# A Mamba layer and an FP4 feed-forward on eight cores: four of sixteen state drives formed by VectorE from broadcast rows of B

## The diff under test

States 0, 4, 8 and 12 no longer go through TensorE. Rows of B are written to DRAM with those of C, and four of them are spread over the partitions by transfers into an SBUF tile, `b_rows`. VectorE multiplies u (128 x 2 x 512, SBUF) by the row and writes the product into the pair of PSUM banks that the scans read: for state 0 before the first state is formed, for the others after the second scan two states ahead. For the other twelve states ScalarE scales all four tiles; `V_SCALED` is empty and `scale_first_u` is gone.

```
--- before.py
+++ after.py
@@ -70,7 +70,7 @@
 DT_X = {5: 1, 12: 2, 19: 3}
 AT_TURN_W = (21,)
 AT_TURN_U = 20
-AT_FIRST_DRIVE = 21
+
 
 
 AT_QUANT = (2, 7, 10, 13)
@@ -90,7 +90,9 @@
 LAST_ADDED = (NS - 1, 0)
 N_DRIVE = 3
 TURN_EARLY = 2
-V_SCALED = (5, 7, 9, 11, 13, 15)
+V_SCALED = ()
+DIRECT = (0, 4, 8, 12)
+TURNED = tuple(s for s in range(NS) if s not in DIRECT)
 LOOK = 2
 LAG = 2
 
@@ -115,7 +117,7 @@
 PACK_FIRST = PACK["W_x"][0]
 
 
-def mamba_ffn_program(nc, x_pre, x_seg, x_rows, pack, w_in_d, w_out_d, w_ffn, c_stage, out):
+def mamba_ffn_program(nc, x_pre, x_seg, x_rows, pack, w_in_d, w_out_d, w_ffn, bc_stage, out):
     ctx = ExitStack()
     with ctx:
         def sb(name, shape, dt=F32):
@@ -170,6 +172,7 @@
         b_tokens = sb("b_tokens", [P, TT, NS])
         u_tokens = sb("u_tokens", [P, TT, NH, P])
         u_scaled = sb("u_scaled", [P, 2, TT, NH, P])
+        b_rows = sb("b_rows", [P, len(DIRECT), T])
         y_gated = sb("y_gated", [P, NH, T])
 
 
@@ -242,7 +245,7 @@
         def turned_u(tile):
             return u_bank[:, tile % 2 * NH * P:(tile % 2 + 1) * NH * P]
 
-        turned_banks = [b_bank[2:4], d_bank, b_bank[0:2]]
+        turned_banks = [row_banks[:, 2:4], d_banks, row_banks[:, 0:2]]
         own_u_bank = wide(kd_banks, 0)
         z_bank = (sum_bank, u_bank)
 
@@ -321,6 +324,8 @@
         u_kept = sem("u_kept")
         u_scaled_ready = sem("u_scaled_ready")
         u_last_scaled = sem("u_last_scaled")
+        direct_ready = sem("direct_ready")
+        b_row_loaded = [sem(f"b_row_loaded{k}") for k in range(len(DIRECT))]
         drive_turned = sem("drive_turned")
         c_staged = sem("c_staged")
         c_loaded = [sem(f"c_loaded{i}") for i in range(N_CROW)]
@@ -371,14 +376,16 @@
             sp.dma_start(x_res[:, :, :], x_rows.rearrange("(t p) d -> p t d", p=P)).then_inc(res_loaded, 16)
             sp.wait_ge(bc_kept, SEG + 1)
             for tile in range(TT):
-                sp.dma_start(c_stage[:, tile * P:(tile + 1) * P],
-                             bc_cols[tile * 2 * NS + NS:(tile + 1) * 2 * NS, :]).then_inc(c_staged, 16)
+                sp.dma_start(bc_stage[:, tile * P:(tile + 1) * P],
+                             bc_cols[tile * 2 * NS:(tile + 1) * 2 * NS, :]).then_inc(c_staged, 16)
             sp.wait_ge(c_staged, 16 * TT)
+            for k, s in enumerate(DIRECT):
+                sp.dma_start(b_rows[:, k], bc_stage[s:s + 1, :].broadcast_to([P, T])).then_inc(b_row_loaded[k], 16)
             sp.wait_ge(u_ready, N_PRE)
             for s in range(NS):
                 if s >= N_CROW:
                     sp.wait_ge(prod_ready, NH * (s - N_CROW + 1))
-                sp.dma_start(c_row_at(s), c_stage[s:s + 1, :].broadcast_to([P, T])).then_inc(c_loaded[s % N_CROW], 16)
+                sp.dma_start(c_row_at(s), bc_stage[NS + s:NS + s + 1, :].broadcast_to([P, T])).then_inc(c_loaded[s % N_CROW], 16)
             for (lo, hi), last_norm in zip(GROUPS, normed[1]):
                 sp.wait_ge(last_norm, hi - lo)
                 sp.dma_start(out[lo * P:hi * P, :].rearrange("(t p) d -> p t d", p=P),
@@ -549,21 +556,20 @@
 
             def turn_drive(s):
 
-                if s == 0:
+                k = TURNED.index(s)
+                pe.wait_ge(u_scaled_ready, k + 1)
+                if k == 0:
                     pe.wait_ge(w_ready, 2 * N_UNITS)
-                    pe.wait_ge(u_last_scaled, 2)
-                else:
-                    pe.wait_ge(u_scaled_ready, s)
                 if s in V_SCALED:
-                    pe.wait_ge(u_last_scaled, V_SCALED.index(s) + 3)
+                    pe.wait_ge(u_last_scaled, V_SCALED.index(s) + 1)
                 if s == 1:
                     pe.wait_ge(h0_step, 1)
                 for half in range(NH):
                     if s >= N_DRIVE:
                         pe.wait_ge(h_ready, NH * (s - N_DRIVE) + half + 1)
                     for tile in range(TT):
-                        last = turn(turned_banks[s % N_DRIVE][half][:, tile * P:(tile + 1) * P],
-                                    u_scaled[:, s % 2, tile, half], ident)
+                        last = turn(turned_banks[s % N_DRIVE][:, half, tile * P:(tile + 1) * P],
+                                    u_scaled[:, k % 2, tile, half], ident)
                     last.then_inc(drive_turned, 1)
 
             def skip(half):
@@ -664,14 +670,13 @@
             sum_up(N_UNITS - 2)
             skip(0)
             sum_up(N_UNITS - 1)
-            turn_drive(0)
             turn_drive(1)
             skip(1)
             for s in range(NS):
                 if s >= LAG:
                     for half in range(NH):
                         add(s - LAG, half)
-                if s + LOOK < NS:
+                if s + LOOK in TURNED:
                     turn_drive(s + LOOK)
             for s in range(NS - LAG, NS):
                 for half in range(NH):
@@ -825,11 +830,12 @@
 
             def scale_u(s):
 
+                k = TURNED.index(s)
                 act.wait_ge(b_kept, 1)
-                if s >= 2:
-                    act.wait_ge(drive_turned, NH * (s - 1))
+                if k >= 2:
+                    act.wait_ge(drive_turned, NH * (k - 1))
                 for tile in range(TT - (s in V_SCALED)):
-                    last = fn(u_scaled[:, s % 2, tile], u_tokens[:, tile], ACT.Copy, scale=b_tokens[:, tile, s:s + 1])
+                    last = fn(u_scaled[:, k % 2, tile], u_tokens[:, tile], ACT.Copy, scale=b_tokens[:, tile, s:s + 1])
                 last.then_inc(u_scaled_ready, 1)
 
             def norm_apply(g, which):
@@ -873,7 +879,7 @@
             for s in range(1, NS):
                 seg_step(s)
                 if s == 1: scale_u(2)
-                if s + TURN_EARLY < NS: scale_u(s + TURN_EARLY)
+                if s + TURN_EARLY in TURNED: scale_u(s + TURN_EARLY)
             nc.scalar.preload_act_table_set("silu_and_others")
             silu_of_z()
             norm_apply(0, 0)
@@ -1063,23 +1069,31 @@
                 if s >= N_H:
                     vec.wait_ge(prod_ready, NH * (s - N_H) + half + 1)
                 vec.wait_ge(own_w_ready, NH * s + half + 1)
-                vec.wait_ge(drive_turned, NH * s + half + 1)
-                w, drive = weight_at(s, half), turned_banks[s % N_DRIVE][half]
+                if s in DIRECT:
+                    vec.wait_ge(direct_ready, DIRECT.index(s) + 1)
+                else:
+                    vec.wait_ge(drive_turned, NH * TURNED.index(s) + half + 1)
+                w, drive = weight_at(s, half), turned_banks[s % N_DRIVE][:, half]
                 V.tensor_tensor_scan(h_at(s, half), w, drive,
                                      h0[:, half, s:s + 1], ALU.mult, ALU.add).then_inc(h_ready, 1)
 
-            def scale_first_u(tiles):
-
-                vec.wait_ge(u_kept, 1)
-                vec.wait_ge(b_kept, 1)
-                for tile in tiles:
-                    last = V.tensor_scalar(u_scaled[:, 0, tile], u_tokens[:, tile], b_tokens[:, tile, 0:1], None, ALU.mult)
-                last.then_inc(u_last_scaled, 1)
+            def direct_drive(s):
+
+                k = DIRECT.index(s)
+                vec.wait_ge(b_row_loaded[k], 16)
+                if s == 0:
+                    vec.wait_ge(u_ready, SEG + 1)
+                    vec.wait_ge(w_ready, 2 * N_UNITS)
+                else:
+                    vec.wait_ge(h_ready, NH * (s - N_DRIVE + 1))
+                V.tensor_tensor(turned_banks[s % N_DRIVE], u[:, :, tokens(SEG)],
+                                b_rows[:, k].unsqueeze(1).broadcast_to([P, NH, T]), ALU.mult).then_inc(direct_ready, 1)
 
             def scale_last_u(s):
 
-                vec.wait_ge(drive_turned, NH * (s - 1))
-                V.tensor_scalar(u_scaled[:, s % 2, TT - 1], u_tokens[:, TT - 1], b_tokens[:, TT - 1, s:s + 1], None,
+                k = TURNED.index(s)
+                vec.wait_ge(drive_turned, NH * (k - 1))
+                V.tensor_scalar(u_scaled[:, k % 2, TT - 1], u_tokens[:, TT - 1], b_tokens[:, TT - 1, s:s + 1], None,
                                 ALU.mult).then_inc(u_last_scaled, 1)
 
             def weigh_h(s, half):
@@ -1183,7 +1197,6 @@
                     clamp(LOGITS[n])
                     keep_bc(LOGITS[n])
                 if n % (2 * NH) == 0: keep_u_side(n // (2 * NH))
-                if n == AT_FIRST_DRIVE: scale_first_u((0, 1))
                 weigh(n)
                 if n in PROJECT: later_taps(*PROJECT[n])
                 if n in LOGITS:
@@ -1193,14 +1206,15 @@
                     for half in range(NH):
                         softplus(c, half)
                         if c < SEG: run_lag(c, half)
-                if n == AT_FIRST_DRIVE: scale_first_u((2, 3))
-
-
+
+
+            direct_drive(0)
             first_state()
             for s in range(NS):
                 scan_step(s, 0)
                 if s + TURN_EARLY in V_SCALED: scale_last_u(s + TURN_EARLY)
                 scan_step(s, 1)
```

(5 more changed lines are left out.)

## The program it belongs to

```
xz = x @ W_in;  x_branch, z = split(xz)
xc = silu(causal_conv4(x_branch) + conv_b)          # 256 channels
B, C, r = split(xc @ W_x);  dt = softplus(r + dt_bias)
for t:  h[d,s] = h[d,s] * exp(dt[d] * A[d,s]) + (dt[d] * xc[d]) * B[s]     # 16 states s
        y[d]   = sum_s h[d,s] * C[s]
x = layernorm(x + (y + xc * D) * silu(z) @ W_out)
x = layernorm(x + fp4_linear(silu(fp4_linear(x, w_gate)) * fp4_linear(x, w_up), w_down))
```

## Baseline

| | before |
|---|---|
| median of 3 runs (lowest to highest) | 186.44 us (186.42 to 186.91) |
| profiled execution, its own time | 185.79 us |
| its span, slowest core (all cores) | 183.8 us (182.3 to 183.8) |
| busy: TensorE matmul, VectorE, ScalarE, GpSimd | 164.6, 145.7, 133.0, 121.8 us |
| first scan of the own tokens starts, last one ends | 112.13 us, 153.05 us |
| 32 scans of 128x512 on VectorE | 1.25 us each |
| 31 products by C on GpSimd (L1284), mean of one, idle before them | 1.28 us, 5.3 us in all |
| 54 scalings of u tiles on ScalarE (L832), mean of one | 0.493 us |
| 16 transfers of a C row, 256 KB each, issue to landing | 4.5 us |

### Profiler output for the unedited kernel

One profiled execution on the slowest core, in us unless ns is written; L12 is line 12 of the kernel. 1 busy time (PEld: TensorE's weight loads), 2 busy tenths in 40 slices (PEclk: granted clock), 3 DMA queues, 4 the chain that ended last, 5 costly groups with the idle time before them and its releaser, 6 DMA issues. The chain is left out here.

```text
span 183.8 us, 2685 instructions; the slowest of 8 cores (182.3 to 183.8 us)
## 1 busy us (share of the span) xinstructions
PE 164.6 (90%) x910; PEld 73.4 (40%) x910; DVE 145.7 (79%) x223; ACT 133.0 (72%) x208; POOL 121.8 (66%) x112
## 2 busy tenths in 40 slices
PE   7899989979999899779779999899999996979991
PEld 2433333322341332231324326546665551734670
DVE  0397998499989399938396768999999998989953
ACT  2039796996769988549896989999999990244340
POOL 3204799529995727996129772999998994573263
PEclk9999999999999999999999999999999999999998
DMA  3493000000000000000007100367677580000001
GB/s 43 135 242 107 0 0 4 0 0 2 4 2 0 0 0 4 2 0 4 0 7 114 57 0 4 45 102 95 109 107 91 100 96 6 4 0 0 0 0 57
DMA packets 4844, 7.07 MB, mean 38 GB/s; under 512 B 672, under 2 KB 2272, under 8 KB 4832
## 3 DMA queue, kind: packets, MB, share of 16 engines
q1 hardware_dynamic: 4544, 6.67, 21.1%
q10 hardware_dynamic: 288, 0.25, 0.4%
HBM read 6.62 MB, written 0.29 MB: 38 GB/s over the span
## 5 line engine op out<-in xcount | busy, mean ns | idle before, releaser
L1268 POOL TENSOR_TENSOR weight<-weight,u_side 128x512 f32<-128x512 f32 (+1 forms) x24 | 43.5, 1823 | 22.2 <-ACT weight L776 12.6
L776 ACT ACTIVATE weight<-row_banks 128x1024 f32<-128x1024 f32 x48 | 46.6, 1023 | 9.5 <-PE row_banks L508 9.3
L1284 POOL TENSOR_TENSOR dt<-lag,xc 128x512 f32<-128x512 f32 x31 | 38.7, 1280 | 5.3 <-DVE lag L1068 4.7
L1048 DVE TENSOR_TENSOR weight<-weight,kd_banks 128x1536 f32<-128x1536 f32 (+1 forms) x24 | 35.2, 1480 | 4.0 <-ACT weight L776 4.0
L508 PE MATMUL row_banks<-a_diag,lag 32*128 32x512 f32 x192 | 35.8, 639 | 1.2 <-ACT weight L776 1.2
L580 PE MATMUL kd_banks<-dt,packed 128*128 128x512 f32 x62 | 29.0, 594 | 1.0 <-DVE dt L1090 1.0
L523 PE MATMUL kd_banks<-weight,b_sides 128*32 128x512 f32 x192 | 25.4, 603 | 3.1 <-POOL weight L1268 2.6
L1068 DVE TENSOR_TENSOR_SCAN lag<-weight,h,row_banks 128x512 f32<-128x512 f32 x22 | 26.7, 1255 | 0.0
L832 ACT ACTIVATE u_scaled<-u_tokens,b_tokens 128x256 f32<-128x256 f32 x54 | 22.9, 493 | 0.0
L823 ACT ACTIVATE weight<-dt,a_neg 128x512 f32<-128x512 f32 x32 | 21.1, 710 | 0.0
L975 DVE SCALAR_TENSOR_TENSOR xc<-kd_banks,packed,xc 128x512 f32<-128x512 f32 x24 | 17.9, 750 | 2.1 <-ACT xc L735 1.5
(11 more groups left out here) (152 smaller groups left out, 232.7 us busy)
## 6 DMA issues: line engine op xcount, KB each, us to landing
xc<-c_stage SPq DMA_DIRECT2D x16, 256.0 KB, 4.5
gate<-in_w_ffn SPq DMA_DIRECT2D x1, 560.0 KB, 5.7
pre_t<-in_x_pre SPq DMA_DIRECT2D x1, 512.0 KB, 7.7
pre_t<-in_x_pre SPq DMA_DIRECT2D x1, 257.5 KB, 5.2
seg_t<-in_x_seg SPq DMA_DIRECT2D x1, 257.5 KB, 5.8
x_res<-in_x_rows SPq DMA_DIRECT2D x1, 256.0 KB, 7.8
out<-out_rows SPq DMA_DIRECT2D x4, 64.0 KB, 1.6
w_in<-in_w_in ACTq DMA_DIRECT2D x1, 128.0 KB, 2.6
```

The lines of the kernel that those rows point to most:

```text
L776: fn(weight[:, 2 * (n % N_RING) + two], row_banks[:, 2 * two:2 * two + 2].rearrange("p b t -> p (b t)"), ACT.Exp).then_inc(w_ready, 1)
L1048: V.tensor_tensor(w, w, by, ALU.mult).then_inc(v_weighted, 1)
L1268: G.tensor_tensor(w, w, by, ALU.mult).then_inc(p_weighted, 1)
L1284: G.tensor_tensor(prod_at(s, half), h_at(s, half), c_row_at(s), ALU.mult).then_inc(prod_ready, 1)
```

## On the chip

Run time went up by 1.3%.

| | before | after |
|---|---|---|
| median (lowest to highest) | 186.43 us (186.07 to 186.98) | 188.91 us (187.74 to 190.01) |
| ratio to the kernel before, 95% interval | | 1.0127 (1.009 to 1.0165) |
| measured a second time | 185.76 us | 187.90 us, 1.0112 (1.0088 to 1.0137) |
| profiled execution, its span on the slowest core | 183.8 us | 188.0 us |
| spans of all cores in it | 182.3 to 183.8 us | 185.1 to 188.0 us |

One of the six runs after the change took 200.5 us, with a granted clock of 0.82 to 0.85 on four cores; the median of 188.91 us counts it (without it the median is 188.30 us), the ratio and the range beside the median leave it out. By the two ratios the change made the kernel 1.1 to 1.3% slower, 2.1 to 2.4 us.

A forecast was written before the change was run, and what follows sets the result against it. The prediction took VectorE, without idle time in the stage of own tokens, as the bound: three drives add 6.3 us, less 3.2 us for scalings removed, 3.1 us more, giving 189.4 us, range 186.8 to 190.9.

The forecast's parts named there:

- VectorE sets the end of the stage: Stage of the kernel's own tokens: VectorE's scans have no idle time ahead; GpSimd's products, 31 of 1.28 us, only follow.
- lighter work for ScalarE (48 scalings where there were 54) and TensorE: 48 tiles instead of 54, 12 states turned instead of 16: no gain while VectorE has no idle time.
- What is taken away and what an undisturbed drive costs: On VectorE: six scalings of u removed save about 3.2 us; three undisturbed drives between scans cost 3.4 us, giving no change.
- The first drive, ahead of state 0: The first added product fits into the 1.57 us that VectorE waits before it transposes the sums.
- A drive beside GpSimd takes 2.1 to 2.2 us: Between scans, each of three VectorE drives takes about 2.1 to 2.2 us beside GpSimd's products; three add 6.3 us.
- one 512-element product that took 1.26 us beside GpSimd: An SBUF by SBUF product took 1.26 us instead of some 0.68; 0.72 us of overlap cost almost 0.6 us.
- I add nothing for the transfers: Transfers of B rows are early and C rows are wanted later than before, so nothing was added.

## Review

### Why the kernel became slower, and where the prediction was right and where not

**Main cause.** The change puts three drives (VectorE's products of u by a row of B, 128x1024, both operands in SBUF) between scans, beside GpSimd's products by C. In these traces such a drive and a GpSimd product that reads SBUF do not work at the same time. When a drive starts, it first waits for the GpSimd product that is running; then, as a rule, GpSimd's next one waits for the drive. In the changed kernel's profiled execution the drives between scans took 1.29 to 2.21 us on seven cores (1.75 to 1.84 us on core 5) instead of 1.20, and on each core two to four of GpSimd's products of 1.27 us were drawn out, to 2.25 to 2.29 us at most. With the drive's first operand read from PSUM instead, and all else left, the drives between scans took 1.20 to 1.22 us, no GpSimd product took over 1.31 us, and the kernel took 186.04 us against 186.09 us before the change (ratio 1.0004, 0.9993 to 1.0015). With the drives left as they are and GpSimd's products cut to 8 of 512 columns, the drives between scans took 1.20 to 1.22 us. The change itself costs 1.1 to 1.3%.

The Trainium skill states this in "SBUF — State Buffer", section "Who interferes with whom": a VectorE instruction with two SBUF inputs contends with a GpSimd instruction that reads SBUF, and whoever issues first has the shared ports for its whole instruction. The traces agree: about 0.7 us of waiting and 1.1 us of work in a drive of 1.84 us, and a GpSimd product of 8 columns stretched from 0.20 to 1.03 us. One drive does not follow that order: on core 7 it started at 141.69 us, and two GpSimd products that started later, at 142.06 and 143.30 us, went ahead of it.

**VectorE sets the end of the stage: right on the slowest core, not on all.** The scans have no idle time ahead of them on any core after the change, and lighter work for ScalarE (48 scalings where there were 54) and TensorE gave nothing. But on five of eight cores GpSimd ended last: behind the last scan VectorE waited 1.23 us for GpSimd's last product, where on the other cores it waited 0.62 us for TensorE.

**What is taken away and what an undisturbed drive costs: right in size, but the two are not alike.** The prediction set six scalings of u, on VectorE, at 3.2 us against three drives at 1.15 us from start to start. With the drives undisturbed (operand in PSUM, rows of C in time) they cost 1.12 us each and the kernel took 185.96 us, 0.1% less than before the change: the two sums cancel. What the prediction overlooked is that the 3.2 us were mostly waiting of the same kind. On core 7 of the kernel before, two scalings and a GpSimd product (two views of the timeline):

```profile
130.26 0.32 DVE L1082 TENSOR_SCALAR u_scaled<-u_tokens,b_tokens 128x256 f32<-128x256 f32 x1
...
140.54 1.28 DVE L1082 TENSOR_SCALAR u_scaled<-u_tokens,b_tokens 128x256 f32<-128x256 f32 x1
...
140.39 1.28 POOL L1284 TENSOR_TENSOR dt<-lag,xc 128x512 f32<-128x512 f32 x1
```

The first started where one GpSimd product gave way to the next and took 0.32 us, with 0.24 us to the next scan. The second started 0.15 us into a GpSimd product and ended 0.15 us behind it, after 1.28 us. The usual scaling, 0.58 us long, also ended 0.15 us behind the GpSimd product that was running when it started. Six undisturbed scalings would be 6 x 0.24 = 1.4 us, an estimate from that row, so more than half of the 3.2 us was already spent waiting for GpSimd. The first drive, ahead of state 0, fitted into VectorE's wait for TensorE as forecast; it took 1.45 us and the wait that remained was 0.18 us.

**A drive beside GpSimd takes 2.1 to 2.2 us: the right mechanism, priced too high on most cores.** The prediction read it from one 512-element product that took 1.26 us beside GpSimd, and then let a drive wait for a whole GpSimd product of 1.25 us. But a drive usually waits only for what is left of the product already running, and gets its turn before the next: 0.7 us in the case followed above in the changed kernel. With GpSimd's products cut to 8 columns, that 512-element operation took 0.69 us, so its reading as 0.68 us of work was sound. Three drives cost 1.75 + 1.67 + 1.69 = 5.1 us from start to start on core 5, where 6.3 us had been forecast; less the 3.2 us of the scalings that is 1.9 us, and from the first scan to the product behind the last one it took 42.85 us there, 1.84 us more than the 41.01 us of the slowest core before. The forecast was 3.1 us more. Over seven cores the three drives cost 4.1 to 5.6 us, and single ones did reach the forecast (2.21 us on core 2); on the slowest core they cost 7.4 us, because of the one long drive described below.

**What the other side pays: missed.** That GpSimd is held up too, by 1.0 us for each drive, wasn't counted. GpSimd had little slack, 31 products of 1.28 us in some 40 us. With the rows of C sent in time it still kept up: it had to wait 0.20 us for VectorE again after each drive. With late rows it ended last on five of eight cores.

**"I add nothing for the transfers": wrong in the changed kernel, though right for the transfers by themselves.** The prediction's reason was that the rows of C would be wanted later. Four rows of B queued ahead of them, and GpSimd's first product, waiting for its row, started 1.6 to 3.1 us behind the first scan over the cores, where it had been some 1.42 us on every core. Adding the same transfers to the kernel before left its median as it was (186.08 us, ratio 1.0003, 0.9984 to 1.0022). Together with the waits of the drives they do seem to cost: with the rows of C sent first the changed kernel took 187.26 us (ratio 1.0069, 1.0047 to 1.0091), without that 187.90 us on another chip (1.0112, 1.0088 to 1.0137). So 1.2 to 1.3 us of the loss is there with every row of C in time, and the best estimate for what the late rows add to it is 0.8 us (1.0112 less 1.0069, of 186 us); the intervals touch, so this share is likely and not shown. With the rows in time the three drives took 1.65 to 1.80 us on all cores. With late rows, in the second measurement, they took from 1.21 to 2.29 us: where in GpSimd's product a drive starts differs from core to core, and the slowest core counts.

**The spread between runs.** The first measurement had runs from 187.74 to 190.01 us. In the slowest, one core alone, with a span of 188.0 us where the seven others had 185.1 to 186.6, had one long drive. The timeline of that core, core 7, in the changed kernel shows it (two views, VectorE and GpSimd):

```profile
141.69 3.99 DVE L1089 TENSOR_TENSOR row_banks<-u,b_rows 128x1024 f32<-128x1024 f32 x1
...
140.84 3.76 POOL L1298 TENSOR_TENSOR dt<-lag,xc 128x512 f32<-128x512 f32 x3
```

GpSimd ran three products one behind the other at full speed, 140.84 to 144.60 us. The drive started during the first of them and was passed by the two others; it did its work only after them and ended at 145.68 us, 2.2 us later than an ordinary one. The kernel's time is that of its slowest core, so one such case in eight cores is seen in full. The other run near the top of the range, 189.51 us, also had one core 1.5 us above all others; no trace of it was kept. What decides whether the drive gets in between two products stays open.

**The sum.** 189.4 us had been forecast (186.44 and 3.1 make 189.5; the prediction doesn't say where 0.1 us went). The medians are 188.91 and 188.30 us with and without the longest run, and 187.90 us the second time. That the forecast came so near the first of them is in part luck: waits of the drives taken too long, 6.3 us for three where seven cores show 4.1 to 5.6 us, were made up for by effects left out, the late rows of C and one core's drive of 3.99 us.

### What to carry to other kernels

Before work moves to VectorE beside a busy GpSimd, count the SBUF operands of the new operation: with two, add what is left of the running GpSimd instruction to its price and its length to GpSimd's, and look whether one operand can come from PSUM. Look at the operations that are taken away in the same light: a scaling of one SBUF tile, written to SBUF, waited for GpSimd too, so the price read from its row was mostly waiting. Put new transfers behind those whose data is wanted next, even where the transfers by themselves cost nothing in the median: here they may have added 0.8 us once GpSimd had no slack left. On a kernel timed by its slowest core, look at the disputed operation on all cores, not on one.

### What the runs showed of the hardware

A VectorE product of 128x1024 float32 costs 1.20 us with one operand in PSUM and 1.21 us with both in SBUF, when nothing is in its way: the second SBUF operand costs nothing until GpSimd reads. That the two engines shut each other out had no regard for size: GpSimd's 8 columns (0.20 us alone, 1.03 us when they started inside a drive) waited for the end of the drive as 512 did. It isn't confined to two SBUF tiles either: a VectorE scaling of 128x256 from SBUF to SBUF by a column took 0.32 us between GpSimd's products and 0.56 to 1.42 us beside them. And a waiting VectorE operation isn't always next: once two GpSimd products that started later went ahead of it, which made 3.99 us of 1.2.
